# Diffusion-transformer kernel: a rearranged beginning, and cross-attention scores of both token halves issued together on half-height array tiles

**Profile.** The page is one execution under the profiler, slowest core; times in us unless marked ns, Lnnn a source line. Parts: engine busy times, 40 slices in busy tenths (PEclk is TensorE's granted clock), DMA queues, the critical chain, the costliest instruction groups (busy, mean ns, idle before and its releaser), DMA issues. The chain is left out here.

```text
span 2029.3 us, 25681 instructions
## 1 busy us (share of the span) xinstructions
PE 1813.0 (89%) x9263; PEld 1113.7 (55%) x9263; DVE 1263.9 (62%) x3356; ACT 773.9 (38%) x1210; POOL 242.4 (12%) x379
## 2 busy tenths in 40 slices
PE   5777778878869899999999999999999998999998
PEld 5454645645545464544645446454564766567565
DVE  2359787878888777668585785767767323131332
ACT  1133333333424435345364453644535322222321
POOL 1120011111011021020210202012021100000000
PEclk9688979979989999999999999999999969999999
DMA  8664105005003015113220231421310100100000
GB/s 281 158 146 113 33 3 124 11 12 123 2 5 100 18 50 143 33 45 98 65 56 17 71 77 53 128 63 49 78 24 4 39 1 26 47 11 0 11 11 11
DMA packets 68972, 118.68 MB, mean 58 GB/s; under 512 B 8551, under 2 KB 28131, under 8 KB 68335
## 3 DMA queue, kind: packets, MB, share of 16 engines
q1 hardware_dynamic: 51533, 93.02, 18.2%
q10 hardware_dynamic: 17314, 24.02, 3.8%
HBM read 74.00 MB, written 39.87 MB: 56 GB/s over the span
## 5 line engine op out<-in xcount | busy, mean ns | idle before, releaser
L1592 ACT ACTIVATE probs<-bank 128x1024 f32<-128x1024 f32 x288 | 294.6, 1023 | 335.7 <-PE bank L1188 291.8
L1875 DVE TENSOR_REDUCE nm<-bank 128x2 f32<-128x1024 f32 x256 | 311.6, 1217 | 139.3 <-PE bank L1162 138.6
L1283 PE MATMUL bank<-hR_all,weights 128*128 128x256 f32 x1024 | 260.9, 402 | 29.8 <-DVE hid L1968 24.2
L1283 PEld LDWEIGHTS bank<-hR_all,weights 128*128 128x128 f32 x1024 | 193.6, 197 | 82.4 <-DVE hid L1968 37.3
L1047 PE MATMUL bank<-weights,hid 128*128 128x256 f32 x832 | 197.1, 392 | 6.2 <-DVE hid L1968 3.3
L1047 PEld LDWEIGHTS bank<-weights,hid 128*128 128x128 f32 x832 | 158.4, 195 | 39.2 <-issue 11.8
L1627 ACT ACTIVATE hid<-bank,vecs 128x256 f32<-128x256 f32 x192 | 83.9, 471 | 231.6 <-PE bank L1283 231.5
L1206 PE MATMUL bank<-probs,v_aug 128*32 128x512 f32 x1024 | 140.8, 623 | 9.8 <-ACT probs L1592 9.1
L1162 PE MATMUL bank<-k_stack,q_stack 56*128 56x512 f32 x512 | 125.2, 485 | 15.5 <-DVE nm L1875 15.0
L1188 PE MATMUL bank<-q_stack,k_stack 64*128 64x512 f32 x512 | 124.8, 484 | 9.4 <-ACT probs L1592 6.7
L1188 PEld LDWEIGHTS bank<-q_stack,k_stack 64*128 64x128 f32 x512 | 48.8, 187 | 134.8 <-issue 104.7
(11 more groups left out here) (252 smaller groups left out, 2905.1 us busy)
## 6 DMA issues: line engine op xcount, KB each, us to landing
q_stack<-q_scratch SPq DMA_DIRECT2D x96, 192.0 KB, 4.6
k_stack<-k_scratch SPq DMA_DIRECT2D x96, 192.0 KB, 5.1
q_scratch<-split SPq DMA_DIRECT2D x24, 512.0 KB, 2.7
k_scratch<-split SPq DMA_DIRECT2D x24, 512.0 KB, 2.8
q_scratch<-split SPq DMA_DIRECT2D x24, 256.0 KB, 3.3
k_scratch<-split SPq DMA_DIRECT2D x24, 256.0 KB, 3.0
gate_rows<-gate_scratch SPq DMA_DIRECT2D x28, 128.0 KB, 3.2
q_stack<-m_rows SPq DMA_DIRECT2D x96, 32.0 KB
```

Source lines behind the costliest of these rows:

```text
L1283: ins = mm(bank[:, R + h, e * HT:(e + 1) * HT], W[L]["m1"][:, k, m * P:(m + 1) * P], hR[h][:, k, :], start=(k == 0), stop=(k == KC - 1))
L1592: act(probs[:, 2 * pair:2 * pair + 2, :], bank[:, K:K + 2, :], ACT.Exp, scale=SCALE).then_inc(p_ok.sem, 1)
L1875: ins = V.tensor_reduce(nm[:, t, 4 * g + 2 * r:4 * g + 2 * r + 2], bank[:, S:S + 2, :], AX.X, ALU.max, negate=True)
```

**Starting point.**

| | value |
|---|---|
| median of 3 runs | 2037.27 us (2034.44 to 2039.8) |
| the profiled execution's own time | 2031.13 us |
| its span | 2029.3 us |
| mean granted TensorE clock | 0.943 |
| TensorE (PE) busy | 1813.0 us, 89% |
| VectorE (DVE) busy | 1263.9 us, 62% |
| ScalarE (ACT) busy | 773.9 us, 38% |
| GpSimd (POOL) busy | 242.4 us, 12% |

**Task.**

```python
def layer(x, cond, ctx, mask, W):              # 16 heads of 16 channels, 64 context tokens
    m = silu(cond) @ W.ada + W.b_ada           # "ada": shifts, scales, gates of this layer
    h = ln(x) * (1 + m.scale_a) + m.shift_a
    x = x + m.gate_a * (self_attention(h) @ W.so + W.b_so)
    q = (ln(x) @ W.q + W.b_q)                  # cross-attention; layer 1 also modulates and gates
    k, v = ctx @ W.kv + W.b_kv                 # layer 2 normalises ctx first
    s = einsum('bqhd,bkhd->bhqk', q, k) / 4    # the scores of the change
    s = where(mask, -inf, s)                   # layer 3 only
    p = softmax(s)                             # layer 1: only the 16 largest of 64
    x = x + einsum('bhqk,bkhd->bqhd', p, v) @ W.co + W.b_co
    h = ln(x) * (1 + m.scale_m) + m.shift_m
    return x + m.gate_m * mlp(h)
# layer 1: windows of 128 tokens, top-16, gated SiLU; layers 2 and 3: all 512 tokens, GELU
# layer 4: router, three experts, gate
```

**Patch.**

1. In L = 1 and 2 `scores_two` takes the place of two `scores` (one per lane). It issues four products for step n of both lanes, each with 64 rows and 256 columns (four heads): lane 0 on rows 0-63 beside lane 1 on rows 64-127, then, after a wait until both are done (`turn_ps`), the two lanes on the other rows. In L = 2 each of the four has its own mask product ahead of it, on the same 64 rows and 256 columns. It needs the predecessors of both lanes.
2. Beginning: layer 0's weights are issued on SyncE's queue behind the first batch of x, no longer by ScalarE ahead of its first copy, and `load_late` comes behind ScalarE's first copies.
3. `ada` of L = 1 and 2 is cut into four parts each, with lowest priority; both may start once `gate_ev` 0 is done (L = 1 also behind the first `qk`). `out_s`, `norm_r` and `sc_ev` of phase 0 wait for the gates or for their writing to HBM where buffers are shared.
4. HOLD and BEHIND, which set the planner's order throughout the three layers, have other values.

```diff
+ADA_PARTS = [1, 4, 4]
 HOLD = {
-    ("A", "ev_a", 0): 40, ("A", "ev_a", 1): -60, ("A", "ev_r", 1): -60, ("A", "ex", 1): -70, ("A", "exp", 2): -100,
...
+    ("A", "ev_a", 1): -25, ("A", "ex", 1): -25, ("A", "exp", 1): -15, ("A", "exp", 2): -115, ("A", "px", 1): -55,
...
-BEHIND = [10.0, 60.0]
+BEHIND = [60.0, 40.0]
...
-        p.add(ln, "PE", "out_s", (i, h), 1.9, [("V", "heads", i, NQ - 1), ("V", "res", i - 1, 2, h), ("A", "gate_ev", 2)])
+        p.add(ln, "PE", "out_s", (i, h), 1.9, [("V", "heads", i, NQ - 1), ("V", "res", i - 1, 2, h), ("A", "gate_ev", 1 + h)])
...
-            p.add(ln, "PE", "scores", (i, h, n), 1.0 if L < 2 else 1.48, free + ([("A", "px", i, 0, 3)] if STAGGER and L == 0 and h and n == 0 else []))
+            if L > 0:
+                if h == 0:
+                    p.add(ln, "PE", "scores_two", (i, n), 1.1 if L < 2 else 1.9, [("G", "kbd", i)] + [d for g in range(2) for d in ([("A", "q", i, g)] if n == 0 else [("V", "smax", i, g, n - 1)] + ([("A", "px", i, g, n - 2)] if n > 1 else []))])
+            else:
+                p.add(ln, "PE", "scores", (i, h, n), 1.0, free + ([("A", "px", i, 0, 3)] if STAGGER and L == 0 and h and n == 0 else []))
...
-        p.add("Y", "PE", "ada", (L,), 15.0 if L == 0 else 10.0, [("S", "ada_load"), ("A", "gate_ev", 1)] if L == 2 else [("A", "gate_ev", 0)] if L else [])
+        for n in range(ADA_PARTS[L]):
+            p.add("Y", "PE", "ada", (L, n), 15.0 if L == 0 else 2.2, ([("S", "ada_load"), ("A", "gate_ev", 0)] if L == 2 else [("A", "gate_ev", 0), ("PE", "qk", 0, 0)] if L else []) if n == 0 else [], behind=1000.0 if L else 0.0)
...
 # SyncE's queue at the start
+                if b == 0:
+                    load_layer(sp, 0)
...
 # TensorE
-            def scores(i, h, n):
-                L, b, t, k = layer_of(i), batch(i), n // KC, n % KC
...
-                ins = mm(bank[:, R + h, :], qT[h][:, k, t * P:(t + 1) * P], k_bd[:, k, :, :], start=True, stop=(L != 2))
-                if L == 2:
-                    ins = mm(bank[:, R + h, :].rearrange("p (h s) -> p h s", h=8), mask_ones[64:96, 0:1].to_broadcast([32, P]),
-                             mask_row[64:96, b:b + 1, :].to_broadcast([32, 8, S2]), start=False, stop=True)
-                ins.then_inc(sx_ps[h].sem, 1)
+            def scores_two(i, n):
+                L, b, t, k = layer_of(i), batch(i), n // KC, n % KC
+                for h in range(2):
+                    scores_free(i, h, n)
+                for turn in range(2):
+                    if turn == 1:
+                        pe.wait_ge(turn_ps, 2 * (NT * (i - NB) + n + 1))
+                    for h in range(2):
+                        e = turn ^ h
+                        rows = slice(HALF * e, HALF * e + HALF)
+                        if L == 2:
+                            mm(bank[:, R + h, e * HT:(e + 1) * HT].rearrange("p (h s) -> p h s", h=4), mask_ones[rows, 0:1].to_broadcast([HALF, P]),
+                               mask_row[rows, b:b + 1, :].to_broadcast([HALF, 4, S2]), start=True, stop=False)
+                        ins = mm(bank[:, R + h, e * HT:(e + 1) * HT], qT[h][rows, k, t * P:(t + 1) * P], k_bd[rows, k, 4 * e:4 * e + 4, :],
+                                 start=(L != 2), stop=True)
+                        ins.then_inc(sx_ps[h].sem if turn else turn_ps, 1)
...
 # ScalarE at the start
-            load_layer(ac, 0)
-            load_late(ac, 0)
-            ac.wait_ge(vecs_ps, 1)
+            ac.wait_ge(start_ps, 1)
...
+            load_late(ac, 0)
```

More of the change, by code:

```diff
@@ L240, in setup @@
         p.add("P", "A", "kx", (i,), 0.45, [("PE", "keys_x", i)])
-        p.add("P", "G", "kbd", (i,), 2.2, [("A", "kx", i), ("PE", "scores", i - 1, 0, 3), ("PE", "scores", i - 1, 1, 3)])
+        p.add("P", "G", "kbd", (i,), 2.2, [("A", "kx", i), ("PE", "scores", i - 1, 0, 3), ("PE", "scores", i - 1, 1, 3), ("PE", "scores_two", i - 1, 3)])
         p.add("P", "PE", "values_x", (i,), 0.96, [("A", "kx", i)])
@@ L295, in norm @@
             p.add(ln, "G", "rstd_r", (i, j, h), 1.07, [("V", "mom_r", i, j, h)])
-            p.add(ln, "V", "norm_r", (i, j, h), 0.67, [("G", "rstd_r", i, j, h)])
+            p.add(ln, "V", "norm_r", (i, j, h), 0.67, [("G", "rstd_r", i, j, h), ("S", "gate_put", 1)])
             p.add(ln, "G", "addb", (i, j, h), 1.23, [("V", "norm_r", i, j, h), ("G", "bg", i, j)])
@@ L309, in scores @@
             free = [("A", "q", i, h), ("G", "kbd", i)] if n == 0 else [("A", "sc_ev", i, h, 0) if L == 0 else ("V", "smax", i, h, 0)] if n == 1 else [("A", "px", i, h, n - 2)]
-            p.add(ln, "PE", "scores", (i, h, n), 1.0 if L < 2 else 1.48, free + ([("A", "px", i, 0, 3)] if STAGGER and L == 0 and h and n == 0 else []))
+            if L > 0:
[3 more added lines that the diff above has]
+                p.add(ln, "PE", "scores", (i, h, n), 1.0, free + ([("A", "px", i, 0, 3)] if STAGGER and L == 0 and h and n == 0 else []))
             if L == 0:
-                p.add(ln, "A", "sc_ev", (i, h, n), 0.5, [("PE", "scores", i, h, n), ("V", "top_mask", i, h, n - 2)])
+                p.add(ln, "A", "sc_ev", (i, h, n), 0.5, [("PE", "scores", i, h, n), ("V", "top_mask", i, h, n - 2), ("S", "gate_put", 2 * h)])
             else:
-                p.add(ln, "V", "smax", (i, h, n), 1.33, [("PE", "scores", i, h, n), ("PE", "pT", i, h, n - 2)])
+                p.add(ln, "V", "smax", (i, h, n), 1.33, [("PE", "scores_two", i, n), ("PE", "pT", i, h, n - 2)])
         def probabilities(n):
@@ L352, in make_plan @@
     for L in range(3):
-        p.add("Y", "PE", "ada", (L,), 15.0 if L == 0 else 10.0, [("S", "ada_load"), ("A", "gate_ev", 1)] if L == 2 else [("A", "gate_ev", 0)] if L else [])
-        p.add("Y", "V", "mod", (L,), 1.2 if L == 0 else 0.9, [("PE", "ada", L)])
+        for n in range(ADA_PARTS[L]):
+            p.add("Y", "PE", "ada", (L, n), 15.0 if L == 0 else 2.2, ([("S", "ada_load"), ("A", "gate_ev", 0)] if L == 2 else [("A", "gate_ev", 0), ("PE", "qk", 0, 0)] if L else []) if n == 0 else [], behind=1000.0 if L else 0.0)
+        p.add("Y", "V", "mod", (L,), 1.2 if L == 0 else 0.9, [("PE", "ada", L, ADA_PARTS[L] - 1)])
         p.add("Y", "PE", "gate_T", (L,), 0.4, [("V", "mod", L)])
@@ L358, in make_plan @@
         if L == 0:
-            p.add("Y", "S", "ada_load", (), 1.4, [("PE", "ada", 0)], lag=12.0)
+            p.add("Y", "S", "ada_load", (), 1.4, [("PE", "ada", 0, 0)], lag=12.0)
     for n in range(WEIGHT_LOADS[0]):
-        p.add("Y", "A", "load", (0, n), 1.6, [] if n else [("PE", "ada", 2)], lag=8.0)
+        p.add("Y", "A", "load", (0, n), 1.6, [] if n else [("PE", "ada", 2, ADA_PARTS[2] - 1)], lag=8.0)
     prepare(0)
@@ L517, in build @@
         gate_tm = [rest_all[0:NB, :, :].rearrange("b h t -> b (h t)"), xn[0:NB, 0:2, :].rearrange("b t c -> b (t c)"),
-                   xn[0:NB, 2:4, :].rearrange("b t c -> b (t c)")]
+                   rest_all[0:NB, 1, :]]
         bank = ctx.enter_context(nc.psum_tensor("bank", [P, 8, T], F32))
@@ L625, in build @@
         consts = sem("consts"); const_r = sem("const_r")
-        vecs_ps = sem("vecs_ps"); vecs_ok = sem("vecs_ok"); cond_ok = sem("cond_ok")
-        ctx_ps = sem("ctx_ps"); ctx_ok = sem("ctx_ok"); ctx_var = sem("ctx_var"); ctx_rstd = sem("ctx_rstd")
+        vecs_ok = sem("vecs_ok"); cond_ok = sem("cond_ok")
+        start_ps = sem("start_ps"); ctx_ok = sem("ctx_ok"); ctx_var = sem("ctx_var"); ctx_rstd = sem("ctx_rstd")
         ctx_n = sem("ctx_n")
@@ L690, in build @@
         sx_ps = sig_h("sx_ps", 4, 4, 4)
+        turn_ps = sem("turn_ps")
         sx_sb = sig_h("sx_sb", 4, 0, 0)
@@ L1025, in _ @@
             pe.wait_ge(d_vecs, 16 * len(VECS))
-            nc.tensor.transpose(bank[:, X, 0:NVEC], vec_rows[0:NVEC, :], ident[0:NVEC, 0:NVEC]).then_inc(vecs_ps, 1)
+            nc.tensor.transpose(bank[:, X, 0:NVEC], vec_rows[0:NVEC, :], ident[0:NVEC, 0:NVEC]).then_inc(start_ps, 1)
             pe.wait_ge(d_ctx, 16)
@@ L1035, in _ @@
                         i = nc.tensor.transpose(bank[:, A + k, g * P:(g + 1) * P], ctx_tm[:, 2 * v + g, k * P:(k + 1) * P], ident[:, :])
-                    i.then_inc(ctx_ps, 1)
+                    i.then_inc(start_ps, 1)
             def transposes(src, bk, done):
@@ L1052, in _, with ada @@
             ADA_BANK = [B, R, R + 1]
[L1054 to L1060, removed]
+            def ada(L, part):
+                if part == 0:
+                    if L == 0:
+                        pe.wait_ge(cond_ok, 1)
+                    else:
+                        pe.wait_ge(gT_ok, 1)
+                    pe.wait_ge(d_ada[L], 16 * KC)
+                n = ADA[L] // ADA_PARTS[L]
+                for m in range(part * n, (part + 1) * n):
                     for k in range(KC):
@@ L1063, in ada @@
                                  start=(k == 0), stop=(k == KC - 1))
-                ins.then_inc(ada_ps, 1)
+                if part == ADA_PARTS[L] - 1:
+                    ins.then_inc(ada_ps, 1)
             def gate_T(L):
```

(33 more changed lines are left out.)

**Predicted.** TensorE's work was taken to bound layers 1 and 2, a chain of loads, copies and ada products the first slice. 2037 less 13 (beginning) less 21 (scores) gave 2003 us; predicted 2004, 8 times in 10 between 1986 and 2026.

**Effect.** New time over old: 0.9892, so faster.

The changed kernel took 2013.15 us (median of 4 runs, 2010.77 to 2021.06) against 2035.86 us for the one before (2034.34 to 2039.8, 4 runs): a ratio of 0.9892, 95% interval 0.9861 to 0.9924, or 22.7 us less. The profiled execution is the slowest of the four, 2021.06 us at a mean granted clock of 0.937; the others had 0.943 to 0.946. So the comparison of the two traces shows only 10 of the 22.7 us.

What follows compares the result with a forecast made beforehand.

Steps and rivals of the forecast that it cites:

- Beginning: Start of the kernel: ada 0 starting sooner gives 3 us, ada 1 and 2 cut and put last give 10; together 13 us.
- Cost of a joint step: Scores in layers 1 and 2: two turns plus a wait replace 1.99 us, saving 0.75 us in each of 16 steps.
- The rival that they would not overlap: Scores: float32 half-row products do not overlap and the new order loses, about 2048 us; slower given 0.07.
- the turn: Scores: one turn of 256 columns in float32, both 64-row halves side by side, should take about 0.5 us.
- The wait between the turns: Scores: an estimated 0.25 us per step between its two turns.
- The mask: Layer 2 scores: four half-wide mask products, paired side by side, cost as much as one, saving 0.49 us more.
- Two thirds of the saved work come out: Scores in layers 1 and 2: of 32 us saved on TensorE, 21 us shorten the kernel.
- the coupling: Scores: lanes wait for each other and VectorE's two maxima per step follow at once, so only two thirds count.
- New priorities: Planned order: new priorities move the time either way; no us counted for them in the sum.

**Why the prediction was right, and which of its steps were not.**

The main cause of the measured 22.7 us (2035.86 to 2013.15 us) is the new beginning. Alone, with the old scores and the old priorities, it took 2011.94 us, a ratio of 0.9910 to the kernel before, or 18 us. Beside the joint stage, under the old priorities, it was worth 14 us (ratios of 1.0143 without it, 1.0076 with it). The other two parts together add about 4 us to the 18 (0.9910 to 0.9892), which is within the intervals: the joint stage costs, the new priorities gain, and they nearly cancel. No run took the beginning out with the new priorities in place; there its lead at the end of L = 0 is down to 2.3 us, and L = 2 is 8.2 us shorter.

- **Direction and size.** The forecast was 2004 us, with a range of 1986 to 2026. The measured 2013.15 us lies inside, 9 us above the likeliest case. That it came so near is in part luck: of its two terms the beginning gave more than forecast, the joint stage nothing that shows (0.9892 with it, 0.9862 without), and the new priorities, put at nothing, made up for part of it.
- **Beginning, forecast 13 us: right in kind, too small, and gained later than forecast.** It was to come from `ada` 0 starting 3 us sooner and from 10 us of `ada` work moved out of the way of the first stages. Measured 18 us. With the loads put back and the order held it was 0.9938, some 13 us: the larger part is the `ada` parts, the gates waited for one by one and the order planned from them. `ada` 0 did start 2.9 us sooner. The lead is not yet there at the first tile (3.6 us sooner, with 9.4 us of `ada` 1 and 2 still ahead of it) but grows over the first batch; which wait gives it there was not isolated. In the kernel with the beginning alone that batch ends 15 us sooner (271.8 against 286.9 us), and 12.5 us are left at the end of L = 0.
- **Cost of a joint step, forecast 1.25 us for L = 1 against 1.99, and 0.49 us more saved for the mask in L = 2: partly mis-sized.** The float32 products on half rows do run side by side: 1.47 us per step of both lanes against 1.99, and in L = 2 1.64 against 2.96. The rival that they would not overlap falls. The mis-sized term is the turn, taken as 0.5 us: it takes 0.70 us from its first matmul to its last end. The wait between the turns, taken as 0.25 us, shows as a gap of only 0.07 us between the matmuls; the weight loads of the second turn wait 0.48 us on average, but mostly while the first turn still runs. The mask saves more than forecast, 0.80 us per step (2.96 - 1.99 before, 1.64 - 1.47 after). So L = 1 saves 8 us instead of 12, L = 2 21 us instead of 20. (By the busy time of the score lines in L = 1, where the old products often stood apart, it is 34.7 to 22.1 us.) The Trainium skill, "TensorEngine Tiling (Array Packing)", section "Restrictions and Gotchas", says that different row tiles cannot access the same PSUM bank at the same time and that software must see to it; by that rule the wait is needed, as both turns write the same bank of a lane, and no run here left it out. The Trainium skill, "TensorE: Matmul & The Clock Gate", section "Part 3: Packing small matmuls — row/col tiling", says that with fewer than 128 rows most of the array sits idle, and that the remedy is to run several matmuls in it at once; the trace agrees, as one 32-row single-pass product over 512 columns took 0.49 us and a pair of 64-row ones over 512 columns 0.50.
- **"Two thirds of the saved work come out", 21 us: this is the step that failed.** It took TensorE's work for the time because its busy share is over nine tenths. At a fixed order that is nearly so: with full-height products put back into the joint stage, every engine's order held, the kernel took 2036.21 us (1.0014 to the kernel before), by the ratios 25 us more than the changed one for 29 us of work. But the joint stage has to be compared with the separate stages, not with itself. The joint stage alone, under the old priorities, made the kernel 29 us slower (2058.99 us, 1.0143); with the new beginning and new priorities but separate stages it took 2004.99 us (0.9862), against 0.9892 with the joint stage. So joining the lanes costs about as much as the half-height tiles give back: from 0.9862 to 1.0014, 31 us, for the joint stage at full height, and 25 us of it back for the tiles. The kernels with joint and with separate stages have different planned orders, so the 31 us are the price of the joint stage and of its order together.
- **What the joining costs.** The forecast named the coupling, but only as a discount on the gain. In L = 2 of the kernel with the joint stage alone TensorE idles 56 us instead of 24, at a clock of 0.93 instead of 0.96. In L = 2 of the changed kernel it idles 32.7 us, against 18.7 with separate stages and the same priority values. The layer's whole difference in time lies in its last batch, 114.3 us against 97.4; but separate stages under the old priorities take 111.4 and 110.5 us there, so 13 of these 17 us lie between kernels that both have separate stages, and are the order's. In it the changed kernel runs 40 us at half clock, where a joint step takes 2.98 us instead of 1.64. The Trainium skill, "TensorE: Matmul & The Clock Gate", section "Part 1: The HAM clock gate (the "warmup" mystery)", says that the clock falls to 1.2 GHz after TensorE has been idle. The trace agrees for the short fall behind a wait of 4.06 us for VectorE (a clock of 0.57 for 4 us, then full for 12). It does not for the long one: TensorE had been busy throughout, at the end with a block of 4-column matmuls. That the coupling and not the rest of the planned order makes the waits longer was not isolated.
- **New priorities, forecast to "move it either way" and put at nothing: right to doubt, mis-sized.** With the joint stage they are worth 37 us (1.0076 under the old values, 0.9892 under the new ones), the largest single effect of all; with separate stages about 10 us. They are paid for in L = 0: from the end of batch 0 to the end of the layer the changed kernel needs 457.4 us, the beginning alone 444.7 us.

The three parts thus do not add up one by one. By one way, beginning -18, new priorities -10, joint stage +6 us; by another, beginning -18, joint stage +34, new priorities -37. The new priorities alone, and those with the joint stage but the old beginning, were not run. Whether other priorities would let the joint stage win was not tried.

**What to carry to other kernels.**

Work taken off a busy engine was worth its time here only at a held order; where the saving needs two independent streams to become one stage, price the joining apart from the saving, by building the joined form at the old cost. With a planned order, take each part of a change with the old priorities as well: the joint stage made a loss of 29 us under one set and nearly none under the other. And look for filler work at the start of the span: cutting up products that nobody needs yet, giving them the lowest priority and waiting for each result by itself gave more here than a faster score stage.

**What the runs showed of the hardware.**

Two float32 matmuls of 64 rows and 256 columns on different halves of the array run side by side like the single-pass ones do. A turn of two, which streams as many columns as one product of 128 rows and 512 columns, took 0.70 us, that product by itself 1.12. A step of two turns took 1.47 us, where two such products back to back took 1.99.

A wait of TensorE for its own last matmul looks longer in the weight loads than it is in the matmuls: 0.47 us for the loads, 0.07 us between the matmuls of the two turns. What the step would take without it was not run.

TensorE's clock fell to half with the engine busy throughout: in the changed kernel after a block of 4-column matmuls had begun at 1621.03 us, for some 40 us, and in the kernel before after the like block had begun at 1629.24 us (a clock of 0.53 from 1632 to 1642). The busy share did not show the fall.
